# Expert weights loaded in eight transfers through the attention, and waits ahead of the second batch's scatters

### What does this kernel compute?

```python
q = _ln(latents, sa_ln_g, sa_ln_b)
x = latents + _mha(q, q, sa_in_w, sa_in_b, sa_out_w, sa_out_b)
qc, kv = _ln(x, ca_q_ln_g, ca_q_ln_b), _ln(tokens, ca_kv_ln_g, ca_kv_ln_b)
x = x + _mha(qc, kv, ca_in_w, ca_in_b, ca_out_w, ca_out_b)
h = _ln(x, ln_g, ln_b)
vals, idx = jax.lax.top_k(h @ rw.T + rb, 2)
gates = jax.nn.softmax(vals, axis=-1)
h1 = jax.nn.gelu(jnp.einsum('nd,efd->enf', hf, fc1_w) + fc1_b[:, None, :], approximate=False)
eo = jnp.einsum('enf,edf->end', h1, fc2_w) + fc2_b[:, None, :]
gathered = eo[idx_f, jnp.arange(N)[:, None], :]
return x + (gathered * gates_f[..., None]).sum(axis=1).reshape(x.shape)
```

### Which lines change?

`load_fc` becomes eight steps, one for each expert, each a DMA of 1028 columns of `fc_sb`. The first stands after `scores:22` and no longer after `mT:0`, `fill:0`, `warm:1` and `max:22`; the last stands after `scores:65`. "stage" waits for all eight. Each of the second batch's four scatter steps waits for an `fc2` step of the first batch: the first one for `fc2:1`, then `fc2:3`, `fc2:5` and `fc2:7`. Apart from `load_fc` the order of the steps is as it was.

```diff
 ORDER_OF_STEPS = """
...
-    max:6 v:1 neg:0 warm:1 qkl:3 warm:5 mT:0 fill:0 warm:1 max:22 load_fc:0 max:17 max:23 k:1 warm:7 scores:6 max:20
+    max:6 v:1 neg:0 warm:1 qkl:3 warm:5 mT:0 fill:0 warm:1 max:22 max:17 max:23 k:1 warm:7 scores:6 max:20 warm:1
...
+    neg:3 max:12 scores:17 mT:3 max:10 warm:1 pv:9 scores:22 load_fc:0 max:13 warm:1 oT:0 scores:16 scores:21 max:14
...
+    scores:31 max:54 ctx_k:0 scores:25 warm:2 max:45 scores:26 pv:15 max:49 scores:28 load_fc:1 max:44 pv:12
...
+    neg:5 max:51 pv:14 oc:3 max:55 kc_diag:0 scores:15 mT:5 max:32 warm:3 scores:9 load_fc:2 max:50 pv:6 scores:11
+    max:52 pv:7 max:36 scores:8 max:37 neg:6 pv:5 mT:6 scores:43 max:38 pv:4 oT:3 oc:1 scores:46 load_fc:3 scores:47
...
+    scores:44 load_fc:4 max:63 proj:0 scores:48-49 pv:23 ln:2 max:60 scores:45 pv:20 scores:51 hat:2 warm:2
...
+    scores:55 pv:25 max:62 scores:33 load_fc:5 pv:26 scores:38 max:57 pv:27 scores:34 max:67 max:66 neg:7 oc:6
+    scores:39 max:64 mT:7 pv:16 scores:35 max:68 scores:37 load_fc:6 oT:5 pv:19 scores:36 max:65 warm:1 max:70 pv:17
...
+    max:72 scores:66 scores:65 load_fc:7 warm:2 oT:7 max:75 scores:64 pv:33 osT:1 max:73 scores:69 scores:68 proj:1
...
@@ -546,6 +547,8 @@
                     pool.wait_ge(hat_ready, QT * (ORDER["hat", 4 + b] + 1))
+                    if b:
+                        pool.wait_ge(m_filled, M_RING["fc2", 2 * (ORDER[step] - QT) + 1] + 1)
@@ -672,9 +675,10 @@
                 elif kind == "load_fc":
-                    act.wait_ge(m_filled, M_RING["qk0", 0] + 1)
-                    act.wait_ge(s_filled, max(S_RING["qk0", g] for g in range(1, G)) + 1)
-                    act.dma_start(fc_sb[:, :, :], fc_w).then_inc(fc_loaded, 16)
+                    if n == 0:
+                        act.wait_ge(m_filled, M_RING["qk0", 0] + 1)
+                        act.wait_ge(s_filled, max(S_RING["qk0", g] for g in range(1, G)) + 1)
+                    act.dma_start(fc_sb[:, n], fc_w[:, n]).then_inc(fc_loaded, 16)
@@ -882,7 +886,7 @@
                 elif kind == "stage":
                     o = ORDER[step]
-                    dve.wait_ge(fc_loaded, 16)
+                    dve.wait_ge(fc_loaded, 16 * E)
```

More of the change, by code:

```diff
@@ L71 @@
     qkl:2 ctx_hat:0 v:0 max:4 clear:3 zero:0 warm:5 max:3 max:0 warm:1 max:5 warm:3 max:7 hT:1 qk0:3 max:2 warm:2
-    max:6 v:1 neg:0 warm:1 qkl:3 warm:5 mT:0 fill:0 warm:1 max:22 load_fc:0 max:17 max:23 k:1 warm:7 scores:6 max:20
-    warm:1 scores:4 warm:3 max:19 warm:3 scores:1 max:21 ctx_T:0 max:16 warm:1 scores:7 warm:1 max:18 warm:3
-    scores:3 max:28 pv:3 max:24 scores:5 neg:2 warm:1 mT:2 max:25 max:31 max:8 q:1 scores:0 pv:2 scores:2 max:11
-    scores:19 warm:2 max:26 warm:1 ctx_vA:0 scores:23 max:30 pv:0 max:29 scores:20 max:27 warm:3 scores:18 max:15
@@ L76 @@
-    pv:1 oc:0 neg:3 max:12 scores:17 mT:3 max:10 warm:1 pv:9 scores:22 max:13 warm:1 oT:0 scores:16 scores:21 max:14
-    pv:11 max:47 scores:30 max:9 pv:10 warm:1 scores:24 max:43 pv:8 max:42 scores:27 warm:2 max:53 neg:1 mT:1 oc:2
-    scores:31 max:54 ctx_k:0 scores:25 warm:2 max:45 scores:26 pv:15 max:49 scores:28 max:44 pv:12 scores:29 max:48
-    warm:1 oT:2 scores:12 scores:14 max:41 max:46 warm:3 scores:13 max:40 warm:1 pv:13 scores:10 neg:5 max:51 pv:14
-    oc:3 max:55 kc_diag:0 scores:15 mT:5 max:32 warm:3 scores:9 max:50 pv:6 scores:11 max:52 pv:7 max:36 scores:8
@@ L81 @@
[L81 to L100, removed]
@@ L101 @@
-    xT:4 stage:16 fc2:13 stage:17 fc2:14 fc1:15-17 stage:18 fc2:15 stage:19 xT:5 fc2:16 stage:20 fc1:18 fc2:17
-    fc1:19 stage:21 fc2:18 fc1:20 stage:22 fc1:21 xT:6 fc2:19 stage:23 save:9 fc2:20 fc1:22 stage:24 fc2:21 save:10
+    max:6 v:1 neg:0 warm:1 qkl:3 warm:5 mT:0 fill:0 warm:1 max:22 max:17 max:23 k:1 warm:7 scores:6 max:20 warm:1
+    scores:4 warm:3 max:19 warm:3 scores:1 max:21 ctx_T:0 max:16 warm:1 scores:7 warm:1 max:18 warm:3 scores:3
+    max:28 pv:3 max:24 scores:5 neg:2 warm:1 mT:2 max:25 max:31 max:8 q:1 scores:0 pv:2 scores:2 max:11 scores:19
@@ new lines @@
+    warm:2 max:26 warm:1 ctx_vA:0 scores:23 max:30 pv:0 max:29 scores:20 max:27 warm:3 scores:18 max:15 pv:1 oc:0
+    neg:3 max:12 scores:17 mT:3 max:10 warm:1 pv:9 scores:22 load_fc:0 max:13 warm:1 oT:0 scores:16 scores:21 max:14
+    pv:11 max:47 scores:30 max:9 pv:10 warm:1 scores:24 max:43 pv:8 max:42 scores:27 warm:2 max:53 neg:1 mT:1 oc:2
+    scores:31 max:54 ctx_k:0 scores:25 warm:2 max:45 scores:26 pv:15 max:49 scores:28 load_fc:1 max:44 pv:12
+    scores:29 max:48 warm:1 oT:2 scores:12 scores:14 max:41 max:46 warm:3 scores:13 max:40 warm:1 pv:13 scores:10
@@ new lines @@
+    neg:5 max:51 pv:14 oc:3 max:55 kc_diag:0 scores:15 mT:5 max:32 warm:3 scores:9 load_fc:2 max:50 pv:6 scores:11
+    max:52 pv:7 max:36 scores:8 max:37 neg:6 pv:5 mT:6 scores:43 max:38 pv:4 oT:3 oc:1 scores:46 load_fc:3 scores:47
+    max:33 warm:2 oT:1 scores:40 warm:1 max:35 scores:42 warm:1 osT:0 max:34 warm:1 scores:41 max:39 pv:21 neg:4
+    scores:44 load_fc:4 max:63 proj:0 scores:48-49 pv:23 ln:2 max:60 scores:45 pv:20 scores:51 hat:2 warm:2
+    scores:50 max:59 mT:4 pv:22 scores:52 max:58 hT:2 max:56 oc:5 max:61 scores:54 q:2 scores:53 pv:24 scores:32
@@ new lines @@
+    scores:55 pv:25 max:62 scores:33 load_fc:5 pv:26 scores:38 max:57 pv:27 scores:34 max:67 max:66 neg:7 oc:6
+    scores:39 max:64 mT:7 pv:16 scores:35 max:68 scores:37 load_fc:6 oT:5 pv:19 scores:36 max:65 warm:1 max:70 pv:17
+    max:69 scores:58 ctx_vB:0 scores:56 max:78 scores:61 pv:18 oT:6 oc:4 neg:8 scores:59 max:71 scores:60 warm:1
+    oT:4 scores:57 max:76 pv:29 mT:8 max:79 scores:62-63 neg:9 pv:28 mT:9 max:77 max:74 neg:11 pv:30-31 oc:7 mT:11
+    max:72 scores:66 scores:65 load_fc:7 warm:2 oT:7 max:75 scores:64 pv:33 osT:1 max:73 scores:69 scores:68 proj:1
@@ new lines @@
+    pv:32 oc:8 scores:75 scores:67 neg:10 ln:3 oT:8 scores:74 hat:3 warm:1 pv:35 mT:10 pv:34 oc:9 hT:3 scores:73
+    warm:1 pv:39 q:3 scores:72 pv:38 oc:11 scores:71 oT:9 scores:70 pv:37 oT:11 pv:36 warm:2 max:80 oc:10 oT:10
+    max:83 max:81 warm:2 max:85 warm:1 osT:2 warm:1 max:82 neg:12 max:86 proj:2 warm:5 mT:12 ln:4 max:84 max:87
+    max:90 hat:4 warm:3 max:95 neg:13 warm:5 mT:13 max:88 max:91 warm:3 hT:4 max:89 warm:2 max:93 warm:2 router:0
+    scores:81 rank:0 scores:79 neg:14 warm:5 mT:14 scores:80 max:92 pv:43 max:94 neg:15 scores:77 prefix:0 scores:76
@@ new lines @@
+    scatter:0 words:0 pv:42 oc:13 mT:15 scores:78 scatter:1 scores:84 scores:83 warm:1 pv:40-41 oT:13 gates:0 oc:12
+    scores:82 stage:0 warm:1 scores:86 scatter:2-3 scores:85 pv:45 pv:44 load_rows:0 oc:14 scores:87 stage:1 oT:12
+    stage:2 pv:46 oT:14 pv:47 stage:3 oc:15 oT:15 warm:5 osT:3 warm:2 proj:3 warm:3 gT:0 ln:5 hat:5 warm:6 xT:0
+    warm:3 hT:5 fc1:0 router:1 fc1:1-2 rank:1 fc2:0 xT:1 fc2:1 save:0 fc1:3 stage:4-5 prefix:1 fc1:4-5 scatter:5
+    save:1 scatter:4 fc2:2 xT:2 stage:6 fc2:3 stage:7 fc2:4 stage:8 fc1:6 scatter:7 save:2 fc2:5 save:3 stage:9
@@ L103 @@
+    fc1:7 fc2:6 stage:10 fc1:8 fc2:7 stage:11 scatter:6 fc1:9-10 save:4 xT:3 fc2:8-9 save:5 fc1:11 stage:12-13
+    save:6 fc2:10 save:7 fc1:12 stage:14 save:8 words:1 load_rows:1 fc2:11 fc1:13 stage:15 fc1:14 fc2:12 xT:4
+    stage:16 fc2:13 stage:17 fc2:14 fc1:15-17 stage:18 fc2:15 stage:19 xT:5 fc2:16 stage:20 fc1:18 fc2:17 fc1:19
+    stage:21 fc2:18 fc1:20 stage:22 fc1:21 xT:6 fc2:19 stage:23 save:9 fc2:20 fc1:22 stage:24 fc2:21 save:10
     fc1:23-24 stage:25 save:11 fc2:22 fc1:25 save:12 xT:7 save:13 stage:26 save:14-15 fc2:23 stage:27 fc1:26 save:16
```

### What does the profiler show before the change?

The page is one execution under the profiler, slowest core; times in us unless marked ns, Lnnn a source line. Parts: engine busy times, 40 slices in busy tenths (PEclk is TensorE's granted clock), DMA queues, the critical chain, the costliest instruction groups (busy, mean ns, idle before and its releaser), DMA issues.

```text
span 284.9 us, 5170 instructions
## 1 busy us (share of the span) xinstructions
PE 249.8 (88%) x1681; PEld 141.7 (50%) x1699; DVE 183.6 (64%) x369; ACT 162.3 (57%) x289; POOL 62.2 (22%) x110
## 2 busy tenths in 40 slices
PE   6999608989999999998999999998999999999640
PEld 2444202333333344333545355533589999999630
DVE  3858503699999889856755359956357644545443
ACT  3464202567676777887967631575286567676400
POOL 3640000000000220100022102047401720035372
PEclk9999955799999999999999999999999999999955
DMA  7025794003002000021000030001501334112232
GB/s 241 27 78 198 262 356 162 0 12 97 10 10 61 2 6 0 5 64 52 1 9 1 5 97 18 2 14 48 156 3 30 93 99 134 39 46 68 64 83 66
DMA packets 17627, 19.37 MB, mean 68 GB/s; under 512 B 2694, under 2 KB 14914, under 8 KB 17474
## 3 DMA queue, kind: packets, MB, share of 16 engines
q1 hardware_dynamic: 15089, 10.36, 12.5%
q10 hardware_dynamic: 1488, 6.59, 6.2%
q0 software_dynamic: 1024, 2.10, 2.6%
HBM read 9.13 MB, written 5.51 MB: 51 GB/s over the span
## 4 chain that ended last, share of the span: by engine, by line
PE 75%; DVE 7%; DMA 7%; issue 4%; POOL 3%; ACT 2%; POOLq 0%; SPq 0%; DVEq 0%; ACTq 0%
PE ps_o L1106 11%; PE ps_r L1086 10%; PE ps_r L1182 9%; PE ps_r L1173 9%; PE ps_o L969 7%; PE ps_r L1044 6%; DMA q_tile<-max_rows 5%; PE ps_x L944 3%; PE ps_r L980 3%; PE ps_o L1118 2%; PE ps_r L1056 2%; PE ps_o L1113 2%; DVE row_max L806 2%; PE ps_x L973 2%; POOL o_tok L563 2%
## 5 line engine op out<-in xcount | busy, mean ns | idle before, releaser
L653 ACT ACTIVATE probs<-ps_r 128x1024 f32<-128x1024 f32 (+1 forms) x88 | 83.7, 985 | 40.1 <-PE ps_r L1086 37.3
L802 DVE TENSOR_REDUCE row_max<-ps_r 128x2 f32<-128x1024 f32 x64 | 75.9, 1221 | 27.9 <-PE ps_r L1044 26.8
L702 ACT ACTIVATE parts<-ps_r,staged 128x128 f32<-128x128 f32 x120 | 33.2, 379 | 17.2 <-PE ps_r L1173 16.0
L1086 PE MATMUL ps_r<-q_tile,k_tile 32*128 32x512 f32 x128 | 30.3, 498 | 12.2 <-DMA q_tile<-max_rows 10.3
L540 POOL CAST max_part<-row_max 128x16 fp32r<-128x16 f32 x16 | 3.1, 196 | 143.2 <-issue 94.2
L1106 PE MATMUL ps_o<-probs,v_aug 128*9 128x512 f32 x256 | 33.9, 605 | 0.0
L969 PE MATMUL ps_o<-ones_bf 128*128 128x512 bf16 x103 | 31.6, 405 | 0.7 <-issue 0.3
L1044 PE MATMUL ps_r<-k_tile,q_tile 32*128 32x512 f32 x128 | 30.8, 493 | 1.2 <-DVE row_max L802 0.6
L1173 PE MATMUL ps_r<-rows_T,staged 128*128 128x128 f32 x240 | 30.8, 277 | 0.5 <-DVE staged L891 0.5
L1182 PE MATMUL ps_r<-staged,parts 128*128 128x128 f32 x240 | 30.7, 275 | 0.0
L806 DVE TENSOR_REDUCE row_max<-ps_r 128x4 f32<-128x616 f32 x32 | 24.3, 793 | 8.1 <-PE ps_r L1056 7.8
(11 more groups left out here) (161 smaller groups left out, 281.1 us busy)
## 6 DMA issues: line engine op xcount, KB each, us to landing
fc_sb<-fc_w ACTq DMA_DIRECT2D x1, 4112.0 KB, 13.6
q_tile<-parts SPq DMA_DIRECT2D x36, 64.0 KB, 2.1
places_in<-o_raw ACTq DMA_DIRECT2D x2, 960.0 KB, 5.2
places_out<-rows_in SPq DMA_DIRECT2D x30, 64.0 KB
rows_in<-places_in SPq DMA_DIRECT2D x6, 256.0 KB, 3.4
k_tile<-parts SPq DMA_DIRECT2D x12, 64.0 KB, 7.7
x_sb<-x SPq DMA_DIRECT2D x2, 256.0 KB, 4.3
fc_sb<-w_rep SPq DMA_DIRECT2D x1, 512.0 KB, 5.1
```

Of the source, the lines that this page charges most:

```text
L653: nc.scalar.activation(probs[:, i:i + w], ps_r[:, slot("s", r), 0:w], ACT.Exp, scale=SCALE).then_inc(s_read, 1)
L702: ins = nc.scalar.activation(hidden[:, n % HIDDEN, c], ps_r[:, slot("s", r), 0, c * P:c * P + P], ACT.Gelu, bias=staged[:, o % STAGES, 2 * ...
L802: nc.vector.tensor_reduce(heads[:, 2 * pair:2 * pair + 2, t], ps_r[:, slot("m", r)], AX.X, ALU.max).then_inc(m_read, 1)
L1086: mm = nc.tensor.matmul(ps_r[:, to, a], keys, q_tile[rows_j, b, g, :], start=True, stop=True, tile_position=(32 * j, 0))
```

### What were the times without the change?

| what | before |
|---|---|
| median of 3 runs | 289.7 us |
| the profiled execution, its time | 286.84 us |
| the profiled execution, its span | 284.9 us |
| TensorE busy | 249.8 us (88%) |
| VectorE busy | 183.6 us (64%) |
| ScalarE busy | 162.3 us (57%) |
| GpSimd busy | 62.2 us (22%) |
| mean granted TensorE clock | 0.946 |

### What was predicted before the run?

TensorE was taken as bound by one small DMA, the first group's maxima, issued just ahead of the 4 MB load. Terms: -10.3 - 4.0 + 1.3 = -13.0 us, 289.7 to 276.7 us, range 272.5 to 283.5 us.

### Faster or slower?

The changed kernel takes 272.62 us (median of 10 runs, 272.37 to 273.95) against 289.51 us for the kernel before (10 runs, 284.97 to 294.68): 16.9 us less by the medians. The two profiled executions differ by 14.4 us (span 284.9 and 270.5 us). The forecast was -13.0 us, to 276.7.

A forecast was written before the change was run, and what follows sets the result against it.

The forecast's parts named there:

- The idle time of 10.3 us: TensorE's wait for the first group's maxima, landing at 43.51 us beside the 4 MB load: all of it goes, -10.3 us.
- The clock gives back 4.0 us: Over 43.5 to 55 us, granted clock 0.65 after the pause should stay near full: up to 0.35 x 11.5 = 4.0 us.
- The eight pieces and seven more issues: Pieces of 514 KB at 1.7 us each, seven more ScalarE DMA issues totalling 2.3 us: charged 1.3 us together.
- The scatter waits: New waits ahead of the second batch's scatters: no cost, the last awaited fc2 step ends at 226.46, its scatter began 227.36.
- The strongest way to no gain: Each piece delays maxima or ScalarE's exponentials on the chain: 8 x 1.7 = 13.6 us, about 290 us; within 2%: 0.09.

### Why was the prediction right, and where it was off?

The main cause: in the kernel before, a single 4 MB weight load was issued 0.15 us behind the first of the two 8 KB moves that bring the first group's row maxima. The maxima landed with the load, 13.7 us after the issue of the first move (in the changed kernel the scores that need them start after 3.3 us, without a wait), and TensorE stood idle for 10.26 us and then ran at a lower clock. With one wait added that holds the same load until the maxima are down, 2.5 us later, the kernel took 276.15 us against 289.49 (the changed kernel 272.62): most of the gain, with nothing split and nothing moved to another step.

- *The idle time of 10.3 us goes, as it is on the chain.* Right. The first scores matmul starts at 33.21 and not 43.51 us. With the clock held up by filler matmuls and the pause left in place the kernel took 282.63 us; from there to the changed kernel's 272.62 is 10.0 us (10.5 between the profiled spans, 281.0 and 270.5), which is the pause.
- *The clock gives back 4.0 us (0.35 of 11.5 us).* Right in its mechanism and in the profiled executions: 14.4 us in all less 10.3 is 4.1, and the filler matmuls gave 3.9. Too small for the medians: there the fillers gave 6.2 us (5.3 by the ratio). The term was sized from one profiled execution, which at 286.84 us was among the faster ones of the kernel before; with 0.946 granted it lost the least to the clock, and others had 0.941 and 0.923. This is the larger part of the miss.
  The Trainium skill, page "TensorE: Matmul & The Clock Gate", section "HAM oscillation — how this bites in real kernels", tells of a kernel whose clock keeps falling where TensorE idles in waits for DMAs. The first fall here agrees: 0.50 in the pause and up to 48 us, 0.65 over 48 to 50. The second does not: 0.63 over 52 to 55 us, with TensorE busy for 2.00 of 2.00 us ahead of it. With the load as one piece at the later step the clock fell at this same place in the list of steps (0.79 over 36 to 43.5 us; the three unused matmuls at 52.8 us in the kernel before stand at 40.3 there) though no pause came before. So the pause is not the only thing that lowers the clock, and why these falls come in some executions and not in others stays open.
- *The eight pieces and seven more issues cost 1.3 us.* This term failed; it is 0. The lead over the kernel before was 14.41 us at 47.94 us, ahead of the first piece (58.24 us), and 14.4 us at the end. A piece even lands in 3.6 us and not in the 1.7 that the charge was made of, but nobody waits: no wait for the maxima's DMA appears in the changed kernel's trace, where the slowest move into `q_tile` took 4.1 us. ScalarE issued the pieces in its slack.
- *The scatter waits cost nothing.* Right: without them 272.79 us, with them 272.62.
- *The strongest way to no gain, each piece holding up a move of maxima by 1.7 us.* It did not happen. Even a single 4 MB load, put at the step of the first piece, took 273.24 us, because it lies nearly whole between two groups of maxima, with only its last 4 us beside the next moves. So of the change's parts it is the moving of the load that pays; the split adds nothing measurable on top.

The sum of -13.0 us stands against -14.4 in the profiled executions (there the unneeded charge of 1.3 is nearly all of it) and -16.9 in the medians (1.3 for the charge and some 2 to 3 for the clock). The time came out at 272.62 us, just above the lower bound of 272.5.

How 8 KB come to wait for 4 MB can be read from the packets. In the kernel before, the load's queue (q10) moved 4.21 MB in 144 packets between 30 and 43.5 us, 29 KB each:

```profile
q10 hardware_dynamic: 144, 4.21, 82.9%
```

An estimate from this line: 82.9% of 13.5 us on 16 engines, over 144 packets, is 1.2 us a packet. The maxima go through the other queue (q1) in packets of 512 B, 16 for each move of 8 KB. They are the packets that count under 2 KB but not under 512 B. In the kernel before, for 34.1 to 34.5 us, then to 35.3, 35.7, 36.5, 36.9, 37.8 and 38.2:

```profile
DMA packets 15, 0.36 MB, mean 910 GB/s; under 512 B 0, under 2 KB 4, under 8 KB 4
DMA packets 6, 0.17 MB, mean 208 GB/s; under 512 B 0, under 2 KB 0, under 8 KB 1
DMA packets 17, 0.34 MB, mean 843 GB/s; under 512 B 0, under 2 KB 4, under 8 KB 7
DMA packets 9, 0.20 MB, mean 254 GB/s; under 512 B 0, under 2 KB 0, under 8 KB 3
DMA packets 18, 0.28 MB, mean 694 GB/s; under 512 B 0, under 2 KB 4, under 8 KB 10
DMA packets 14, 0.28 MB, mean 306 GB/s; under 512 B 0, under 2 KB 0, under 8 KB 6
DMA packets 18, 0.28 MB, mean 694 GB/s; under 512 B 0, under 2 KB 4, under 8 KB 10
```

The first move's 16 packets go four at a time, one round every 1.2 us, and from one to the next 16 packets of the load pass (11 and 5, 10 and 6, 8 and 8), as many as there are DMA engines. The second move's 16 follow only between 40.2 and 43.4 us, where the load ends. So each 512 B packet waits for one long packet: the two moves need eight rounds, and the load has nine (an estimate, 144 packets on 16 engines). What the 4 us ahead of the first round consist of is not shown.

The Trainium skill, page "DMA: Bandwidth & Descriptors", section "Queues, rings and completion order", says that each DMA engine takes turns between the queues that have work and changes only at the end of a packet. The trace agrees, with its four packets a round of 1.2 us.

With eight pieces of 4.1 KB rows in the same place the load went in 1048 packets of 3.7 KB, and q1 moved 0.80 MB in the same stretch and not 0.46:

```profile
q10 hardware_dynamic: 1048, 3.85, 76.6%
```

There all 16 packets of the first move passed within 32.9 to 33.2 us, those of the second within 34.3 to 34.8, and the maxima were down after 5.2 us. With eight pieces cut by partitions, whose rows are 32.9 KB long again, it took 12.9 us, but not by the same rounds: the 16 packets of a move passed together (34.9 to 35.6 and 39.9 to 40.6 us), and some 5 us went by ahead of each. That run shows that eight transfers are no help by themselves; how much of its wait is the length of its rows and how much their slowness, it does not separate.

### What carries over to other kernels?

A bulk load that nobody needs for a long time should not be issued beside a small transfer that everybody waits for: look at what lands together with it, and put it between two such transfers, or behind a wait on an engine that has slack there. Count a pause of TensorE twice, once for its length and once for the lower clock behind it, and size the second from several executions. Before splitting a load try moving it. Where it must run beside small moves, look at the length of its rows: beside rows of 4.1 KB over all partitions the maxima took 5.2 us, beside rows of 32.9 KB they took 13.7.

### What did the runs show of the hardware?

- A 512 B packet on one queue waits for a whole packet of the other: beside 29 KB packets a move's 16 packets passed four at a time, 1.2 us apart, beside 3.7 KB packets all within 0.3 us.
- During eight transfers of 16 neighbouring partitions each, the DMA engines, 95% busy, moved 109 GB/s in all (43 to 70 us; the load's queue 2.63 of the 2.94 MB, 97 GB/s), where with the same rows over all 128 partitions they moved 341 GB/s at 91% (36 to 43.5 us). The Trainium skill, page "SBUF — State Buffer", section "Door 1: The DMA port swizzle (why `[64,N]` ≈ `[32,N]`)", ties a transfer's bandwidth to how many of 16 ports its partitions reach. By its figures, an estimate: 16 neighbouring partitions reach 4 of the 16, and a quarter of 436 GB/s is 109. The trace agrees, with its 97 to 109 GB/s.
- Issuing eight loads back to back took ScalarE 5.27 us (4.70 with rows by partitions), where one alone takes 0.33 us: 8 x 0.33 = 2.6 us would be expected.
- The spread of the kernel before (286.6 to 292.6 us in 7 executions) shrank to 0.3 us in 4 when TensorE was kept busy through its one long pause.
- The granted clock also fell with TensorE busy for 7.50 of 7.50 us and no pause in front (0.79 over 36 to 43.5 us, with the single load at the later step).
